# Input tiles behind every second basis tile, one VectorE pass for a block's four low one-hots, two transposed tiles in the residual buffers

### What does this kernel compute?

```python
def segment_sum(src, seg, n): return jax.ops.segment_sum(src, seg, n)

# layer 0: x @ W0.T, aggregation with dinv[row]*dinv[col] and self loops, batch norm, gelu, + x
# layer 1: twice relu(h @ Ws + (segment_sum(h[src], dst) / max(deg, 1)) @ Wn + b)
# layer 2: twice, with a relu between
w = jnp.einsum('rb,bio->rio', att, basis)          # 2 relations from 30 bases of 512x512
gate = jax.nn.sigmoid(x_j @ gate_w[r, :, 0])       # x_j = x[col]
msgs = gate[:, None] * x_j @ w[r]                  # chosen by edge_type
out = segment_sum(msg, row, n) + x @ root + bias
# layer 3: relu((h + segment_sum(h[src], dst)) @ W1 + b1) @ W2 + b2
x = layernorm(x + layer(x))                        # after each of the four
```

### What was edited?

The input tiles of x are queued behind every second basis tile instead of every third. The four low one-hots of a window's fixed chunks are written by one VectorE comparison of 512 columns, from a new f16 copy of the low source bits; the four key one-hots stay, and the first pair is released after two of them. The transposed tiles 2, 3, 8 and 9 of the first unit go to the buffers xr (which hold x tiles before and residual tiles later) instead of a part of Zraw that basis tiles occupy; their transposes no longer wait for the mix, and tiles 2 and 3 are issued behind the last window, ahead of the mix's last evacuation. The reload of x into xr waits for the dense products.

```diff
--- before.py
+++ after.py
@@ -157,8 +157,9 @@
         w_n = zview(4 * NWIN).bitcast(i32)
         w_p = zview(4 * NWIN).bitcast(f32)
         w_c = [zview(4 * NWIN).bitcast(f32) for _ in range(2)]
-
-        zview(2 * (2 * NT * D) - (2 * (KEYS + P) * (2 * OH + MORE) + 5 * 4 * NWIN))
+        lo_h = zview(2 * CHUNKS)
+
+        zview(2 * (2 * NT * D) - (2 * (KEYS + P) * (2 * OH + MORE) + 5 * 4 * NWIN + 2 * CHUNKS))
         B = zview(2 * 2 * NT * REL * P).rearrange("p (j s r c) -> p j s r c", j=2, s=NT, r=REL)
         mix_in = [stage[:, q, :] for q in range(KT)] + [zview(4 * D).bitcast(f32) for _ in range(MIX_SLOTS - KT)]
 
@@ -240,7 +241,7 @@
         s_wsc = sem("s_wsc")
         s_whi = sem("s_whi")
         s_wlo = sem("s_wlo")
-        s_hT = {n: sem(f"s_hT_{n}") for n in ("a", "b", "w1a", "w1b", "mida", "midb", "fara", "farb", "wsta", "wstb", "stga", "stgb")}
+        s_hT = {n: sem(f"s_hT_{n}") for n in ("a", "b", "w1a", "w1b", "xra", "xrb", "fara", "farb", "wsta", "wstb", "stga", "stgb")}
         s_d = sem("s_d")
         s_ready = sem("s_ready")
         s_zhi = {u: sem(f"s_zhi{u}") for u in range(6)}
@@ -403,12 +404,11 @@
             return flat.rearrange("p (h d) -> p h d", h=2)
 
         far = Zraw[:, 4 * NT * D - 4 * D:]
-        mid = Zraw[:, 3 * NT * D:3 * NT * D + 4 * D]
-        HT_SLOT = {"mida": halves_view(mid[:, 0:2 * D]), "midb": halves_view(mid[:, 2 * D:]), "a": hT[:, 0], "b": hT[:, 1], "fara": halves_view(far[:, 0:2 * D]), "farb": halves_view(far[:, 2 * D:])}
-        for n, buffer in (("w1", w1), ("wst", wst), ("stg", stage)):
+        HT_SLOT = {"a": hT[:, 0], "b": hT[:, 1], "fara": halves_view(far[:, 0:2 * D]), "farb": halves_view(far[:, 2 * D:])}
+        for n, buffer in (("w1", w1), ("xr", xr), ("wst", wst), ("stg", stage)):
             for i, side in enumerate("ab"):
                 HT_SLOT[n + side] = halves_view(buffer[:, i, :].bitcast(f16))
-        HT_RING = {0: ["w1a", "w1b", "mida", "midb", "a", "b"], 2: ["a", "b", "fara", "farb"], 3: ["a", "b", "wsta", "wstb"],
+        HT_RING = {0: ["w1a", "w1b", "xra", "xrb", "a", "b"], 2: ["a", "b", "fara", "farb"], 3: ["a", "b", "wsta", "wstb"],
                    4: ["a", "b", "stga", "stgb"], 5: ["a", "b", "stga", "stgb"], 6: ["a", "b", "stga", "stgb"]}
         HT_NAMES = {(u, t): HT_RING[u][t % len(HT_RING[u])] if u != 1 else {6: "fara", 7: "farb"}.get(t, "ab"[t % 2])
                     for u in range(NU) for t in range(NT)}
@@ -451,17 +451,17 @@
             sp.dma_start(dstr[0:HC, :, :], dst_r).then_inc(e_row, 16)
             for b2 in range(2):
                 sp.dma_start(attp[b2 * 64:(b2 + 1) * 64, :], att1[b2:b2 + 1, :].broadcast_to([64, BASES])).then_inc(e_att, 16)
-            def load_mix(g, first=0, end=PAIRS):
-                for b in range(first, end):
-                    n = g * PAIRS + b
+            def load_mix(first, end):
+                for n in range(first, end):
+                    g, b = divmod(n, PAIRS)
                     wait(sp, s_mx, n - MIX_SLOTS + 1)
                     sp.dma_start(mix_in[n % MIX_SLOTS], basis1[g, b, :, :]).then_inc(mx_full[n % MIX_SLOTS], 16)
 
-            load_mix(0, 0, MIX_FIRST)
+            load_mix(0, MIX_FIRST)
             sp.dma_start(dst_i, dst_t).then_inc(e_edge, 16)
             sp.dma_start(typ_i, typ_t).then_inc(e_edge, 16)
             sp.dma_start(src_i, src_t).then_inc(e_edge, 16)
-            load_mix(0, MIX_FIRST)
+            load_mix(MIX_FIRST, PAIRS)
 
             def load_x(t):
                 rows = min(P, N - t * P)
@@ -470,12 +470,11 @@
                 sp.dma_start(x_in(t)[0:rows, :], x[t * P:t * P + rows, :]).then_inc(e_x, 16)
 
             for t in range(NT):
-                load_mix(1 + t // 5, 3 * (t % 5), 3 * (t % 5) + 3)
+                load_mix(PAIRS + 2 * t, PAIRS + 2 * t + 2)
                 load_x(t)
             for tile, vec in ((b0T, b0), (gamT, gamma), (betT, beta)):
                 sp.dma_start(tile[:, :], vec).then_inc(s_bn, 16)
-            for mix_group in range(3, GROUPS):
-                load_mix(mix_group)
+            load_mix(PAIRS + 2 * NT, PAIRS * GROUPS)
             sp.dma_start(att[:, :, :].rearrange("p r b -> p (r b)"),
                          att2.rearrange("(a r) b -> a (r b)", a=1).broadcast_to([P, REL * BASES])).then_inc(s_att, 16)
             sp.wait_ge(s_mx, PAIRS * GROUPS)
@@ -790,6 +789,8 @@
                     if t:
                         for g in COUNT_STEPS[i]:
                             turned_out(t - 1, g, count_bank(t - 1, g))
+                    if w == NWIN - 1:
+                        turn_to(4, 0)
                     for g in range(groups_done(w - 1) if w else 1, groups_done(w)):
                         mixed_out(g)
                     first, odd = divmod(w - XS_FROM, 2)
@@ -816,10 +817,8 @@
                     act.wait_ge(s_ready, NT * u + t + 1)
                     for before, tile in hT_before(u, t)[-1:]:
                         act.wait_ge(s_d, NT * before + tile + 1)
-                    if slot[:2] == "w1" and t < 2:
+                    if slot[:2] in ("w1", "xr") and t < 4:
                         act.wait_ge(s_ready, NT)
-                    elif slot[:3] == "mid" and t < 4:
-                        act.wait_ge(s_mx, PAIRS * GROUPS)
                     elif slot[:3] == "far" and u == 1:
                         act.wait_ge(s_tb, NT)
                     elif slot[:3] == "wst" and t < 4:
@@ -835,7 +834,7 @@
                 if t > 1:
                     act.wait_ge(s_v, t - 1)
                 else:
-                    act.wait_ge(x_hi, NT)
+                    act.wait_ge(s_d, NT)
                 rows = min(P, N - t * P)
                 act.dma_start(xr[0:rows, t % 2, :], x[t * P:t * P + rows, :]).then_inc(e_again[t % 2], 16)
 
@@ -1114,6 +1113,7 @@
             v.tensor_scalar(src_i, src_i, P - 1, None, ALU.bitwise_and)
             link(v.tensor_copy(key_f, typ_i))
             v.tensor_copy(lo_f, src_i)
+            v.tensor_copy(lo_h, src_i)
             link(v.scalar_tensor_tensor(key_f, dst_i, float(REL * NT), key_f, ALU.mult, ALU.add))
             link(v.tensor_tensor(src_f, src_f, lo_f, ALU.subtract))
             link(v.scalar_tensor_tensor(key_f, src_f, float(REL) / P, key_f, ALU.mult, ALU.add))
@@ -1135,31 +1135,41 @@
             dve.wait_ge(s_tbl, 1)
             dve.wait_ge(s_const, 8)
 
-            def chunk_of(w, slot, c):
-
-                v.tensor_scalar(oh_lo[:, ds(slot * P, P)], iota_n[:, 0:P], lo_f[:, ds(c, 1)], None, ALU.is_equal)
+            def key_of(w, slot, c):
+
                 return v.tensor_scalar(oh_key[:, ds(slot * KEYS, KEYS)], iota_n,
                                        wkey[:, w:w + 1], key_f[:, ds(c, 1)], ALU.add, ALU.is_equal)
 
-            def pair_of(w, pair, c):
-
-                chunk_of(w, 2 * pair, c)
-                return chunk_of(w, 2 * pair + 1, c + 1)
+            def chunk_of(w, slot, c):
+
+                v.tensor_scalar(oh_lo[:, ds(slot * P, P)], iota_n[:, 0:P], lo_f[:, ds(c, 1)], None, ALU.is_equal)
+                return key_of(w, slot, c)
+
+            def lows_of(slot, c):
+
+                n = 2 * FIXED
+                v.tensor_tensor(oh_lo[:, slot * P:(slot + n) * P].rearrange("p (c k) -> p c k", c=n),
+                                iota_n[:, 0:P].rearrange("p (c k) -> p c k", c=1).broadcast_to([P, n, P]),
+                                lo_h[:, ds(c, n)].rearrange("p (c k) -> p c k", k=1).broadcast_to([P, n, P]), ALU.is_equal)
 
             def windows(w0, w1_):
                 ends = "the chunks of a window end at the last chunk"
                 for w in range(w0, w1_):
                     first, more, base = window_range(dve, w)
                     wait(dve, s_win, w - 1)
-                    pair_of(w, FIXED * (w % 2), first).then_inc(s_oh, 1)
+                    slot = 2 * FIXED * (w % 2)
+                    lows_of(slot, first)
+                    key_of(w, slot, first)
+                    key_of(w, slot + 1, first + 1).then_inc(s_oh, 1)
                     with dve.Fori(0, more) as i:
                         c = nc.s_assert_within(dve.snap(first + i + 2 * FIXED), 0, CHUNKS - 1,
                                                skip_runtime_bounds_check_because=ends)
                         n = dve.snap(base + i)
                         dve.wait_ge(s_moreu, n + 1)
                         chunk_of(w, dve.snap((n & (MORE - 1)) + 2 * OH), c).then_inc(s_more, 1)
-                    pair_of(w, FIXED * (w % 2) + 1, nc.s_assert_within(dve.snap(first + 2), 0, CHUNKS - 2,
-                                                                       skip_runtime_bounds_check_because=ends)).then_inc(s_oh, 1)
+                    for q in range(2, 4):
+                        last = key_of(w, slot + q, first + q)
+                    last.then_inc(s_oh, 1)
 
             def sum_counts(t):
```

(10 more changed lines are left out.)

### Where does the old version spend its time?

How to read it: one execution, slowest core, us unless ns; L and a number is a source line. 1 busy time by engine, 2 the same in 40 slices (tenths; PEclk the granted TensorE clock), 3 DMA queues, 4 the chain that set the end, 5 groups by cost and what they waited for, 6 DMA issues and landing times.

```text
span 933.7 us, 12912 instructions
## 1 busy us (share of the span) xinstructions
PE 888.9 (95%) x4258; PEld 428.9 (46%) x4258; DVE 668.8 (72%) x1405; ACT 280.8 (30%) x431; POOL 85.5 (9%) x66
## 2 busy tenths in 40 slices
PE   7989999979987999989999899999999999999997
PEld 3544555535545544434444344444444444444443
DVE  6868888847996789798999988995324245552347
ACT  0323444633953213424132211113411131032321
POOL 1000011120330002103021000001300010010000
PEclk9999999999997999999999999999999999999999
DMA  8854656667635595789653665440031013322128
GB/s 264 311 171 141 176 171 194 179 128 211 194 111 139 152 228 161 197 247 173 183 116 104 167 153 166 129 120 12 26 79 32 1 57 115 89 66 47 36 66 234
DMA packets 134889, 129.50 MB, mean 139 GB/s; under 512 B 80687, under 2 KB 81156, under 8 KB 134826
## 3 DMA queue, kind: packets, MB, share of 16 engines
q10 hardware_dynamic: 96192, 60.25, 25.6%
q1 hardware_dynamic: 38634, 68.45, 25.0%
HBM read 97.80 MB, written 12.52 MB: 118 GB/s over the span
## 4 chain that ended last, share of the span: by engine, by line
PE 61%; DVE 18%; DMA 7%; issue 5%; ACT 4%; DVEq 3%; POOL 1%; ACTq 0%; SPq 0%
PE Dp L667 25%; PE Dp L697 24%; PE T L621 6%; DVE acc L1252 4%; DMA stage<-in_basis 3%; PE Dp L573 3%; DVE Zraw L1141 2%; DMA wst<-mixd 2%; DVE Zraw L1140 1%; DVE Zraw L1363 1%; ACT W L1011 1%; PE T L667 1%; DVEq L1140 1%; ACT wst L864 1%; DVE w L1381 1%
## 5 line engine op out<-in xcount | busy, mean ns | idle before, releaser
L667 PE MATMUL Dp<-W,hT 128*128 128x512 f16 x792 | 176.2, 381 | 3.8 <-DMA hT<-S 3.8
L697 PE MATMUL Dp<-Zraw,A 128*128 128x512 f16 x800 | 173.0, 379 | 0.0
L1252 DVE SCALAR_TENSOR_TENSOR acc<-stage,att,acc 128x512 f32<-128x512 f32 x232 | 163.6, 769 | 6.2 <-DMA stage<-in_basis 6.2
L697 PE MATMUL Dp<-Zraw,AT 128*128 128x512 f16 x600 | 130.3, 379 | 0.3 <-DVE Zraw L1321 0.2
L667 PEld LDWEIGHTS Dp<-W,hT 128*128 128x128 f16 x792 | 77.7, 98 | 97.5 <-DMA hT<-S 4.6
L697 PEld LDWEIGHTS Dp<-Zraw,A 128*128 128x128 f16 x800 | 78.3, 98 | 94.4
L1141 DVE TENSOR_SCALAR Zraw<-hT,w 128x640 f16<-128x640 f16 (+1 forms) x209 | 96.4, 461 | 0.8 <-issue 0.7
L697 PEld LDWEIGHTS Dp<-Zraw,AT 128*128 128x128 f16 x600 | 58.6, 98 | 71.6 <-DVE Zraw L1321 0.7
L573 PE MATMUL Dp<-Zraw 128*128 128x320 f16 (+1 forms) x418 | 67.1, 307 | 9.2 <-DVE Zraw L1141 9.1
L1140 DVE TENSOR_SCALAR Zraw<-hT,w 128x128 f16<-128x128 f16 (+1 forms) x209 | 59.3, 284 | 22.1 <-issue 15.7
L1381 DVE SCALAR_TENSOR_TENSOR w<-Dp,aggc,S 128x512 f32<-128x512 f32 x40 | 29.9, 747 | 59.6 <-PE Dp L697 53.6
(11 more groups left out here) (172 smaller groups left out, 935.7 us busy)
## 6 DMA issues: line engine op xcount, KB each, us to landing
stage<-in_basis SPq DMA_DIRECT2D x180, 256.0 KB, 3.1
Zraw<-in_basis SPq DMA_DIRECT2D x60, 256.0 KB, 3.2
xres<-w ACTq DMA_DIRECT2D x30, 256.0 KB, 2.3
xr<-xres ACTq DMA_DIRECT2D x30, 256.0 KB, 3.0
wst<-in_Wn ACTq DMA_DIRECT2D x4, 1024.0 KB, 5.6
wst<-in_Ws ACTq DMA_DIRECT2D x4, 1024.0 KB, 6.3
wst<-mixd ACTq DMA_DIRECT2D x4, 1024.0 KB, 5.9
wst<-in_root ACTq DMA_DIRECT2D x3, 1024.0 KB, 6.6
```

The source lines that it names most:

```text
L667: last = nc.tensor.matmul(dense_bank(u, t, m), turned[:, hp, k * P:(k + 1) * P], weights_of(u, m)[:, wp, k, :], start=(n == 0), stop=(n == ...
L697: last = nc.tensor.matmul(sum_bank(t), a[:, k, ds(t * P, P)], Z[:, r, h, k, :], start=(n == 0), stop=(n == count - 1))
L1252: last = v.scalar_tensor_tensor(part, stage[:, q, :], a, part, ALU.mult, ALU.add)
```

### How fast was the old version?

| what | value |
|---|---|
| median of 3 runs | 933.22 us (931.15 to 935.43) |
| the profiled execution | 935.52 us, span 933.7 us |
| TensorE (PE) busy | 888.9 us, 95% |
| VectorE (DVE) busy | 668.8 us, 72% |
| ScalarE (ACT) busy | 280.8 us, 30% |
| granted clock, mean | 0.982 |

### What happened to the run time?

The kernel now needs 1.6% less time.

| | before | after |
|---|---|---|
| median | 932.18 us (930.58 to 935.43, the three runs above and a fourth) | 918.35 us (917.20 to 920.00, 4 runs) |
| ratio, 95% interval | | 0.9843 (0.9821 to 0.9865) |
| profiled execution, its span | 935.52 us, 933.7 us | 917.20 us, 915.4 us |
| granted clock, mean | 0.982 | 0.985 |
| last result of the first mix taken up (L780; L779 after) | 197.2 us | 183.9 us |

By the ratio the change is worth 1.57%, 14.6 us of 932.18 us; the two medians differ by 13.8 us. The two profiled executions lie 18.3 us apart, because that of before was the slowest of its kernel and that of after the fastest; differences read from this pair alone are therefore some 4 us too large.

The account below looks back on a forecast made before the run. TensorE was taken to set the pace of the first 200 us, with VectorE close behind. Gains of 6 us (waits), 2.5 us (clock) and 2.4 us (third transposed tile) summed to 11 us, giving 922 us, range 914 to 929 us.

Parts of the forecast that it names:

- 6 us for the waits: First 200 us: of 9.1 us in six TensorE waits for a one-hot, 6 us were counted as gained.
- 2.5 us for the clock: TensorE from 60 to 100 us: clock 0.91 lost 3.6 us; with steadier work 2.5 us were counted back.
- 2.4 us for the third transposed tile: TensorE's loss to the third transposed tile, 2.4 us, was expected to go entirely.
- VectorE gets back 0.5 to 0.7 us per window: VectorE's windows: one 512-column pass replaces four of 281 ns, saving 20 us or more over 40 windows, mostly off the path.
- I keep a third of the 9.1 us: TensorE's one-hot waits: a third stays, as VectorE still has the maxima of x and weights in order; 6 us gained.
- what follows shifts as a whole: After the first 200 us: later work hangs on this stage in fixed order, so it shifts as a whole, to 922 us.
- The way to the other side: DMA, 20 to 40 us: ten x tiles drawn ahead could starve the mix by 7.6 us, giving 941 us; slower: chance 0.03.

### Why was the prediction right, and which terms were off?

The forecast was 922 us with a range of 914 to 929 us; the kernel took 918.35 us. The main cause of the gain is what the forecast named: TensorE sets the pace of the first 200 us, and it no longer stands idle, or runs at a lower clock, for one-hots that VectorE delivers late. It waited 9.1 us for them before and 0.3 us after, and its granted clock from 60 to 100 us rose from 0.91 to 1.00. With the x tiles earlier and the one-pass comparison, and nothing else, the first mix ended 13.2 us earlier and the kernel was 11.4 us faster (ratio 0.9878); the two transposed tiles alone brought 3.9 us (0.9958).

The forecast's sum was 11 us and the ratio gives 14.6 us, since all three of its terms were too small: 6 us for the waits, where 8.8 us went; 2.5 us for the clock, where the 3.6 us that it counted as lost went; 2.4 us for the third transposed tile, whose part measured 3.9 us. The three add up to more than 14.6 us; the waits and the clock are read from the one traced execution of before, its slowest.

The two parts for VectorE work on different waits, which the forecast summed as one.

- The earlier x tiles alone won 6.8 us. Before, VectorE stood 6.7 us for the last tile of x, TensorE then stood up to 3.6 us for a one-hot, and its granted clock was 0.91 from 60 to 100 us; with only the x tiles moved, no wait for a one-hot up to 180 us was longer than 0.9 us and the clock from 60 to 100 us was 1.00.
- The one-pass comparison alone won 5.2 us. The long waits and the clock of 0.91 stayed, but the short waits went and TensorE was full from 100 to 190 us.
- The two together won 11.4 us, close to the sum of 12.0 us.

The step "VectorE gets back 0.5 to 0.7 us per window" was too high. The new pass was put at 0.45 to 0.65 us, from an f16 sum of 1280 columns in 816 ns, with a start-up or else at half that rate; it took 712 ns on the mean, so 0.41 us came back. Both came together. The f16 sums of 128 columns (225 ns) and of 1280 columns give a start-up of some 0.16 us and 0.51 ns a column; with twice that per column, 512 columns come to an estimated 0.68 us, and the median of the pass was 692 ns. Its second operand repeats one element along the row. With a packed operand in its place the same pass took 426 ns (median), where the line gives 0.42 us. By the Trainium skill, page "VectorE: DVE Perf Modes", section "What auto-detection actually checks", the engine takes its mode of two results per cycle, the highest for an operation of two sources, if every tensor is 16-bit with a step of plus or minus one. The two medians agree with that. The miss did no harm, since no term of the sum was worked out from it and VectorE already waits 15.0 us for TensorE ahead of this pass after the change; with the packed operand the kernel took 916.30 us, some 2 us less, which lies within the intervals.

The step "I keep a third of the 9.1 us" was too cautious. It supposed that the maxima of x and of the weights, still in VectorE's order, would go on to hold TensorE up. With only the x tiles moved, the longest wait behind them was 0.9 us, at 75 us; with the one-pass comparison as well, it was 0.3 us. That VectorE makes up for them within the window by which it may run ahead is inferred, not shown. The 6 us of this term and the 2.5 us for the clock make 8.5 us; order and one-pass comparison together measured 11.4 us.

The forecast did not have one part of this wait: a collision at the end of the windows. In the kernel before, VectorE's last one-hots met GpSimd's first pass over the weights. The timeline of VectorE before, 187 to 193 us (start, length, line):

```profile
186.67 0.44 DVE L1141 TENSOR_SCALAR Zraw<-hT,w 128x640 f16<-128x640 f16 x1
187.16 1.24 DVE L1140 TENSOR_SCALAR Zraw<-hT,w 128x128 f16 x1
188.32 2.30 DVE L1141 TENSOR_SCALAR Zraw<-hT,w 128x640 f16 x1
190.54 2.11 DVE L1140 TENSOR_SCALAR Zraw<-hT,w 128x128 f16<-128x128 f16 x1
```

and of GpSimd before, 184 to 197 us:

```profile
187.19 1.15 POOL L548 TENSOR_TENSOR S<-w,S 128x512 f16<-128x512 f32 x1 [7.13 <-ACT S L808]
188.31 4.28 POOL L531 TENSOR_TENSOR W<-wst,W 128x1024 f16<-128x1024 f32 x2
```

Three one-hots that otherwise take 0.25 to 0.44 us took 1.24, 2.30 and 2.11 us, each about as long as the GpSimd pass beside it (1.15 us, then twice some 2.1 us), and TensorE waited 1.9 us for them. After, VectorE's last one-hots end ahead of that pass. VectorE and GpSimd after, 173 to 182 us:

```profile
174.43 1.33 DVE L1140 TENSOR_SCALAR Zraw<-hT,w 128x640 f16 x3
```

```profile
176.91 4.21 POOL L530 TENSOR_TENSOR W<-wst,W 128x1024 f16<-128x1024 f32 x2
```

The collision of the last one-hots is in the traces of all three kernels with the old low one-hots (before, the x tiles alone, the transposed tiles alone) and in none of those with the new pass. With the x tiles alone it still cost TensorE a wait of 1.92 us, and behind it the six f32 products took 4.49 us instead of 2.79 us, with the granted clock at 0.66 from 185 to 190 us. These are 3.6 us of the 6.5 us by which the one-pass comparison, added to the order, brought the end of the first mix forward (190.5 to 184.0 us). So in these traces more than half of what it adds comes from the end of the windows and not from the short waits along them. It is read from one execution of each kernel; before, the same wait cost no clock (the six products took 2.79 us), and no run took the collision away by itself.

The step "the third transposed tile cost TensorE 2.4 us" named the right wait and left out what follows it. Behind the wait the product of that tile took 4.33 us instead of 2.59 us, another 1.7 us; together 4.1 us, as the stretch from the end of the mix to the last dense product shrank from 34.5 us to 30.4 us with this part alone. A matmul there took up to 634 ns against 379 ns, and the granted clock from 207 to 209 us was 0.50, so the product ran in part at the lower clock level, 1.2 instead of 2.4 GHz. The loss of clock is no fixed price of this wait: with the order and the one-pass comparison in, a wait of 2.7 us for the same tile was followed by a product of 2.76 us at a clock of 1.00, and there the transposed tiles bring 3.4 us. From 60 to 100 us before, the clock fell in the same way behind the two long waits, in stretches of 5 us: 0.80 and 0.86 from 60 to 70 us and 0.85 and 0.81 from 80 to 90 us, with 1.00 in the others. The Trainium skill, page "TensorE: Matmul & The Clock Gate", section "Part 1: The HAM clock gate", has the clock in two states only, which are set by how busy the engine has been. The trace agrees: a granted clock of 0.91 over 20 us is then a mean of the two.

The step "what follows shifts as a whole" held: the first aggregation product over AT began at 350.9 us before and 332.5 us after, and the products over A went from 580.9 to 562.1 us and at their end from 831.0 to 812.2 us, 18.4 to 18.8 us in the two profiled executions, whose spans differ by 18.3 us.

The way to the other side, a mix starved of basis tiles by x tiles drawn ahead, did not come: from 20 to 40 us the DMA engines moved 380 GB/s after against 343 GB/s before, and TensorE waited for no basis tile beyond the first.

### What carries over to other kernels?

Where two engines keep nearly the same pace, the wait at a late input and the width of the second engine's work are separate losses: look for few long waits (an input, 3.6 and 2.3 us here) and several short ones (the work, or a collision with a third engine, as the one of 1.9 us here), and mend both. Look behind each wait of TensorE also for time that its next products lose at the lower clock, and read that from the product's own length (4.33 against 2.59 us); it came behind some of the waits here and not behind others. Once the second engine has slack, expect little from shorter passes.

### What did the runs show of the hardware?

- While GpSimd's tensor passes over f32 tiles in SBUF ran, VectorE's one-hot passes came out about as long as they: 2.30 and 2.11 us instead of 0.44 and 0.25 us, beside two GpSimd passes of 4.28 us in all. The kernel after still has such meetings earlier in the windows: one of its 40 new passes took 1.57 us beside a GpSimd pass of 1.16 us, at 119 us. By the Trainium skill, page "SBUF — State Buffer", section "Who interferes with whom", the ports that the two engines share are under an exclusive lock; these lines agree.
- An f16 comparison of 512 columns took 692 ns with an operand that repeats an element along the row, and 426 ns with both operands packed along it.
- A repeat of whole rows (four times the same 128 columns) costs nothing that shows: it is in the pass of 426 ns, and f16 sums without it, of 128 columns in 225 ns and of 1280 in 816 ns, put 512 columns at an estimated 0.42 us.
